# Staggering the start addresses of TensorE's operands in a fused layernorm, gated FFN, power-series branch and quantized linear layer

**Trace summary.** One profiled execution on the slowest core, in us unless ns is written; L12 is line 12 of the kernel. 1 busy time (PEld: TensorE's weight loads), 2 busy tenths in 40 slices (PEclk: granted clock), 3 DMA queues, 4 the chain that ended last, 5 costly groups with the idle time before them and its releaser, 6 DMA issues.

```text
span 72.7 us, 1195 instructions; the slowest of 8 cores (72.1 to 72.7 us)
## 1 busy us (share of the span) xinstructions
PE 67.9 (94%) x435; PEld 58.6 (81%) x435; DVE 55.8 (77%) x103; ACT 36.4 (50%) x67; POOL 7.6 (10%) x17
## 2 busy tenths in 40 slices
PE   4994999999999999999999999999999999999950
PEld 1311799999998999898999999898888888878940
DVE  0059898759776999999989596699899997378730
ACT  6200895575649797795959192835603800304000
POOL 4014006400000000000000000000000000803600
PEclk9999999999999999999999999999999999999999
DMA  0899989999978999999999860000000000000052
GB/s 5 272 164 260 309 276 334 334 337 290 394 256 301 382 317 386 318 338 342 325 326 254 272 168 0 0 0 9 0 0 0 0 0 0 0 0 0 0 217 72
DMA packets 5189, 13.18 MB, mean 181 GB/s; under 512 B 576, under 2 KB 832, under 8 KB 5056
## 3 DMA queue, kind: packets, MB, share of 16 engines
q1 hardware_dynamic: 5184, 13.11, 57.4%
HBM read 12.59 MB, written 0.52 MB: 180 GB/s over the span
## 4 chain that ended last, share of the span: by engine, by line
PE 87%; DMA 6%; DVE 3%; SPq 1%; issue 0%
PE gu_bank L432 39%; PE sum_bank L410 32%; PE gu_bank L540 8%; DMA X<-x 6%; PE gu_bank L451 2%; PE turn_bank L417 2%; PE sum_bank L451 2%; DVE bn L582 1%; PE gu_bank L417 1%; DVE out_sb L744 1%; SPq L250 1%; DVE xhat L699 0%; PE gu_bank L425 0%; PE turn_bank L484 0%; DVE mean_var L584 0%
## 5 line engine op out<-in xcount | busy, mean ns | idle before, releaser
L432 PE MATMUL gu_bank<-xT_hi,gu_w 128*128 128x256 f32 x160 | 23.4, 280 | 0.0
L432 PEld LDWEIGHTS gu_bank<-xT_hi,gu_w 128*128 128x128 f32 x160 | 21.2, 188 | 0.6
L410 PE MATMUL sum_bank<-down_w,hT 128*128 128x512 f32 x60 | 15.4, 392 | 0.0
L432 PE MATMUL gu_bank<-xT_lo,gu_w 128*128 128x256 f32 x80 | 12.6, 279 | 0.0
L610 DVE TENSOR_TENSOR gu_w<-gu_raw,gu_w 128x1024 fp32r<-128x1024 f32 x9 | 11.0, 1221 | 1.9 <-ACT gu_w L318 1.9
L410 PEld LDWEIGHTS sum_bank<-down_w,hT 128*128 128x128 f32 x60 | 10.7, 188 | 1.9
L432 PEld LDWEIGHTS gu_bank<-xT_lo,gu_w 128*128 128x128 f32 x80 | 10.7, 188 | 0.0
L410 PE MATMUL sum_bank<-fuse_w,rT 128*128 128x512 f32 x42 | 10.1, 392 | 0.0
L318 ACT ACTIVATE gu_w<-gu_raw 128x1024 fp32r<-128x1024 f32 x9 | 9.4, 1049 | 0.0
L410 PEld LDWEIGHTS sum_bank<-fuse_w,rT 128*128 128x128 f32 x42 | 7.8, 188 | 1.6
L300 ACT ACTIVATE xT_hi<-turn_bank 128x256 fp32r<-128x256 f32 (+1 forms) x4 | 2.0, 492 | 13.1 <-PE turn_bank L417 13.1
(11 more groups left out here) (69 smaller groups left out, 75.7 us busy)
## 6 DMA issues: line engine op xcount, KB each, us to landing
gu_raw<-pairs SPq DMA_DIRECT2D x11, 512.0 KB, 11.0
third_raw<-thirds SPq DMA_DIRECT2D x11, 256.0 KB, 10.2
gu_raw<-first SPq DMA_DIRECT2D x4, 256.0 KB, 5.9
q_val<-q_w SPq DMA_DIRECT2D x1, 1024.0 KB, 10.8
gu_raw<-branch SPq DMA_DIRECT2D x1, 515.5 KB, 7.9
X<-x SPq DMA_DIRECT2D x2, 256.0 KB, 3.8
q_zero<-q_zeros SPq DMA_DIRECT2D x1, 256.0 KB, 11.8
q_scale<-q_scales SPq DMA_DIRECT2D x1, 256.0 KB, 12.3
```

What stands on the lines that cost most here:

```text
L410: mm = pe.matmul(ps, a, b, start=(first and j == 0), stop=(last and j == len(pairs) - 1))
L432: mm = pe.matmul(gu_bank[s % GU_BANKS][:, half * T:(half + 1) * T], gu_w[:, s % GU_SLOTS, part, col:col + P], xT[:, k, :], start=(first an ...
```

**Old kernel.**

| what | value |
|---|---|
| time, median of 3 runs | 74.44 us (74.31 to 75.54) |
| time of the profiled execution | 74.44 us |
| its span on the slowest core (core 6) | 72.7 us (cores: 72.1 to 72.7) |
| TensorE matmul / weight load busy | 67.9 us (94%) / 58.6 us (81%) |
| VectorE / ScalarE / GpSimd busy | 55.8 us (77%) / 36.4 us (50%) / 7.6 us (10%) |
| granted TensorE clock, mean | 0.995 to 1.000 of full speed on every core |
| DMA | 13.18 MB, mean 181 GB/s |

**Reference program.**

```python
def _L0_attn_ref(hidden_states, ...):
    approx_up = hidden_states @ up_w.T                  # up_w, gate_w: (128, 512)
    delta = hidden_states @ gate_w.T - local_point
    neg_factor = jnp.where(delta > 0, 1.0, -1.0)
    delta_abs = jnp.abs(delta)
    log_delta = jnp.log(delta_abs)
    keep = delta_abs <= 2.5
    approx_out = approx_up @ local_approx_output.T
    for idx in range(6):
        m = idx + 1
        dterm = jnp.exp(log_delta * m - discount_factor[idx])
        if m % 2 == 1: dterm = dterm * neg_factor
        tmp = dterm * approx_up
        if m > 4: tmp = tmp * keep
        approx_out = approx_out + tmp @ fuse_weight[:, :, idx].T   # (512, 128) for each of 6 powers
    ffn_out = silu(hidden_states @ ffn_gate_w.T) * (hidden_states @ ffn_up_w.T) @ ffn_down_w.T  # F = 1248
    return approx_out + ffn_out

def _L0_ffn_ref(x, qweight, scales, zeros, bias):
    w = ((qweight.reshape(-1, 32) - zeros) * scales).reshape(512, 512)
    return jnp.einsum('bsi,oi->bso', x, w) + bias

x = hidden_states                                        # (4, 512, 512) fp32
x = x + _L0_attn_ref(_layernorm(x), ...)
x = x + _L0_ffn_ref(_layernorm(x), ...)
```

**Change tried.** The free dimension of four buffers gets other pitches, in floats (32 floats are 128 bytes). In `gu_w` a slot begins 8 floats further (mod 32) than the slot before, the gate half at 4 and the up half at 8 floats past the slot's start, and the high and low parts a multiple of 32 apart. In `fuse_w` power m begins at 4m floats (mod 32), both parts alike. In `hT` slot f begins at 8f, both parts alike. A slot of `gu_raw` grows from 1031 to 1056 floats. So the two halves of a weight slot, and neighbouring powers, no longer lie in one run: the 1024-element copies and subtractions of ScalarE and VectorE become accesses of 2 runs of 512. `down_w`, `rT`, `xT_hi`, `xT_lo` and `q_split` keep their layout, but those allocated behind `gu_raw` begin at another address. No instruction is added or taken away.

```diff
 H_SLOTS = 3
 GU_BANKS = 4
 DOWN_LAG = 2
+
+
+LINE = 32
+GU_LEAD, GU_HALF_PITCH, GU_PART_PITCH, GU_SLOT_PITCH = 4, 512 + 4, 33 * LINE, 66 * LINE + 8
+FUSE_PITCH, FUSE_PART_PITCH = 512 + 4, 113 * LINE
+H_PITCH = 512 + 8
 BRANCH_STEP = 2
 
 
@@ -81,18 +87,18 @@
 
         xT_hi = sb("xT_hi", [P, K, T], F32R)
         xT_lo = sb("xT_lo", [P, K, T], F32R)
-        gu_raw = sb("gu_raw", [P, GU_RAW_SLOTS, RAW_W], F32)
+        gu_raw = sb("gu_raw", [P, GU_RAW_SLOTS, -(-RAW_W // LINE) * LINE], F32)
         third_raw = sb("third_raw", [P, THIRD_RAW_SLOTS, H], F32)
-        gu_w = sb("gu_w", [P, GU_SLOTS, 2, GUW], F32R)
+        gu_w = sb("gu_w", [P, GU_SLOTS * GU_SLOT_PITCH + LINE - 3 * 8], F32R)
         down_w = sb("down_w", [P, DOWN_SLOTS, 2, H], F32R)
-        fuse_w = sb("fuse_w", [P, 2, POWERS, H], F32R)
+        fuse_w = sb("fuse_w", [P, 2 * FUSE_PART_PITCH], F32R)
         q_val = sb("q_val", [P, K, H], F32)
         q_zero = sb("q_zero", [P, H], F32)
         q_scale = sb("q_scale", [P, H], F32)
         q_split = sb("q_split", [P, 2, K, H], F32R)
         silu_gate = sb("silu_gate", [P, 2, T], F32)
         h = sb("h", [P, 2, T], F32)
-        hT = sb("hT", [P, H_SLOTS, 2, T], F32R)
+        hT = sb("hT", [P, LINE * -(-H_SLOTS * H_PITCH // LINE)], F32R)
         power = sb("power", [P, POWERS, T], F32)
         kept = sb("kept", [P, T], F32)
         delta = sb("delta", [P, T], F32)
@@ -198,6 +204,23 @@
         def parts_with(i, k):
             return [p for p, (tile, k0, ks, _) in enumerate(SECOND) if tile == i and k0 <= k < k0 + ks]
 
+        def gu_part(s, part):
+
+            at = GU_LEAD + (s % GU_SLOTS) * GU_SLOT_PITCH + part * GU_PART_PITCH
+            return gu_w[:, at:at + 2 * GU_HALF_PITCH].rearrange("p (h n) -> p h n", h=2)[:, :, 0:H]
+
+        def raw_halves(slot):
+            return gu_raw[:, slot, 0:GUW].rearrange("p (h n) -> p h n", h=2)
+
+        def fuse_part(part, m, n):
+
+            at = part * FUSE_PART_PITCH + m * FUSE_PITCH
+            return fuse_w[:, at:at + n * FUSE_PITCH].rearrange("p (m n) -> p m n", m=n)[:, :, 0:H]
+
+        def h_part(f, part):
+            at = (f % H_SLOTS) * H_PITCH + part * T
+            return hT[:, at:at + T]
+
         def token_tile(i):
             return slice(i * P, (i + 1) * P)
 
@@ -227,7 +250,7 @@
                         sp.wait_ge(point_copied, 1)
                         sp.wait_ge(minus_disc_ready, 1)
                 if i == BRANCH_STEP:
-                    sp.dma_start(gu_raw[:, slot, :], branch[:, :]).then_inc(gu_loaded[slot], 16)
+                    sp.dma_start(gu_raw[:, slot, 0:RAW_W], branch[:, :]).then_inc(gu_loaded[slot], 16)
                 else:
                     sp.dma_start(gu_raw[:, slot, 0:GUW], pairs[i - 2 - (i > BRANCH_STEP), :, :]) \
                         .then_inc(gu_loaded[slot], 16)
@@ -304,23 +327,23 @@
             def half_gu_hi(i, half):
                 act.wait_ge((half_loaded, gu_loaded)[half][i], 16)
                 cols = slice(half * H, (half + 1) * H)
-                act.activation(gu_w[:, i, 0, cols], gu_raw[:, i, cols], ACT.Copy).then_inc(gu_hi, 1)
+                act.activation(gu_part(i, 0)[:, half, :], gu_raw[:, i, cols], ACT.Copy).then_inc(gu_hi, 1)
 
             def split_gu(i):
                 act.wait_ge(gu_loaded[i % GU_RAW_SLOTS], 16 * (i // GU_RAW_SLOTS + 1))
                 if i < STEPS:
                     if i >= GU_SLOTS:
                         act.wait_ge(gu_done, i - GU_SLOTS + 1)
-                    dst = gu_w[:, i % GU_SLOTS, 0, :]
+                    dst = gu_part(i, 0)
                 else:
                     m = 1 + 2 * (i - STEPS)
-                    dst = fuse_w[:, 0, m:m + 2, :].rearrange("p m n -> p (m n)")
-                act.activation(dst, gu_raw[:, i % GU_RAW_SLOTS, 0:GUW], ACT.Copy).then_inc(gu_hi, 1)
+                    dst = fuse_part(0, m, 2)
+                act.activation(dst, raw_halves(i % GU_RAW_SLOTS), ACT.Copy).then_inc(gu_hi, 1)
 
             def split_third(s):
                 act.wait_ge(third_loaded[s % THIRD_RAW_SLOTS], 16 * (s // THIRD_RAW_SLOTS + 1))
                 if s == BRANCH_STEP:
-                    dst = fuse_w[:, 0, 0, :]
+                    dst = fuse_part(0, 0, 1)[:, 0, :]
                 else:
                     f = chunk_of(s)
                     dst = down_w[:, f % DOWN_SLOTS, 0, :]
@@ -353,7 +376,7 @@
                     src = h[:, f % 2, :]
                 if f >= H_SLOTS:
                     act.wait_ge(down_done, f - H_SLOTS + 1)
-                act.activation(hT[:, f % H_SLOTS, 0, :], src, ACT.Copy).then_inc(h_hi, 1)
+                act.activation(h_part(f, 0), src, ACT.Copy).then_inc(h_hi, 1)
 
             def split_power(m):
                 if m == 0:
@@ -427,9 +450,9 @@
 
             def half_term(s, half, part, xT, first, last):
 
+                weights = gu_part(s, part)[:, half, :]
                 for k in range(K):
-                    col = half * H + k * P
-                    mm = pe.matmul(gu_bank[s % GU_BANKS][:, half * T:(half + 1) * T], gu_w[:, s % GU_SLOTS, part, col:col + P], xT[:, k, :],
+                    mm = pe.matmul(gu_bank[s % GU_BANKS][:, half * T:(half + 1) * T], weights[:, k * P:(k + 1) * P], xT[:, k, :],
                                    start=(first and k == 0), stop=(last and k == K - 1))
                 return mm
 
@@ -449,7 +472,7 @@
 
                 for k in ks:
                     mm = pe.matmul(first_bank[i][:, 0:2 * P], xT[:, k, token_tile(i)],
-                                   gu_w[:, 0, part, 2 * k * P:2 * (k + 1) * P],
+                                   gu_part(0, part)[:, 2 * k // K, 2 * k % K * P:(2 * k % K + 2) * P],
                                    start=(first and k == ks[0]), stop=(last and k == ks[-1]))
                 return mm
 
@@ -510,7 +533,7 @@
                 if i == 0:
                     pe.wait_ge(h_lo, f + 1)
                     pe.wait_ge(third_lo, step_of(f) + 1)
-                return into_sum(i, hT[:, f % H_SLOTS, 0, token_tile(i)], hT[:, f % H_SLOTS, 1, token_tile(i)],
+                return into_sum(i, h_part(f, 0)[:, token_tile(i)], h_part(f, 1)[:, token_tile(i)],
                                 down_w[:, f % DOWN_SLOTS, 0, :], down_w[:, f % DOWN_SLOTS, 1, :],
                                 f == 0, last)
 
@@ -522,7 +545,7 @@
                     else:
                         pe.wait_ge(gu_lo, gu_lo_count(STEPS + (m - 1) // 2))
                 into_sum(i, rT[:, m, 0, token_tile(i)], rT[:, m, 1, token_tile(i)],
-                         fuse_w[:, 0, m, :], fuse_w[:, 1, m, :], False, False)
+                         fuse_part(0, m, 1)[:, 0, :], fuse_part(1, m, 1)[:, 0, :], False, False)
 
             def linear(n, hook=None):
                 i, c, w = OUT_PARTS[n]
@@ -597,23 +620,23 @@
             def half_gu_split(i, half):
                 dve.wait_ge(gu_hi, gu_hi_count(i, half))
                 cols = slice(half * H, (half + 1) * H)
-                dve.tensor_tensor(gu_w[:, i, 1, cols], gu_raw[:, i, cols], gu_w[:, i, 0, cols].bitcast(F32),
+                dve.tensor_tensor(gu_part(i, 1)[:, half, :], gu_raw[:, i, cols], gu_part(i, 0)[:, half, :].bitcast(F32),
                                   ALU.subtract).then_inc(gu_lo if i else first_gu_lo, 1)
 
             def split_gu(i):
                 dve.wait_ge(gu_hi, gu_hi_count(i))
                 if i < STEPS:
-                    hi, lo = gu_w[:, i % GU_SLOTS, 0, :], gu_w[:, i % GU_SLOTS, 1, :]
+                    hi, lo = gu_part(i, 0), gu_part(i, 1)
                 else:
                     m = 1 + 2 * (i - STEPS)
-                    hi, lo = (fuse_w[:, part, m:m + 2, :].rearrange("p m n -> p (m n)") for part in range(2))
-                dve.tensor_tensor(lo, gu_raw[:, i % GU_RAW_SLOTS, 0:GUW], hi.bitcast(F32), ALU.subtract) \
+                    hi, lo = fuse_part(0, m, 2), fuse_part(1, m, 2)
+                dve.tensor_tensor(lo, raw_halves(i % GU_RAW_SLOTS), hi.bitcast(F32), ALU.subtract) \
                     .then_inc(gu_lo, 1)
 
             def split_third(s):
                 dve.wait_ge(third_hi, s + 1)
                 if s == BRANCH_STEP:
-                    hi, lo = fuse_w[:, 0, 0, :], fuse_w[:, 1, 0, :]
+                    hi, lo = fuse_part(0, 0, 1)[:, 0, :], fuse_part(1, 0, 1)[:, 0, :]
                 else:
                     slot = chunk_of(s) % DOWN_SLOTS
                     hi, lo = down_w[:, slot, 0, :], down_w[:, slot, 1, :]
@@ -638,8 +661,7 @@
             def split_h(f):
                 dve.wait_ge(h_hi, f + 1)
                 src = turn_bank[0][:, 0:T] if f == 0 else h[:, f % 2, :]
-                dve.tensor_tensor(hT[:, f % H_SLOTS, 1, :], src,
-                                  hT[:, f % H_SLOTS, 0, :].bitcast(F32), ALU.subtract).then_inc(h_lo, 1)
+                dve.tensor_tensor(h_part(f, 1), src, h_part(f, 0).bitcast(F32), ALU.subtract).then_inc(h_lo, 1)
 
             def branch_delta():
```

**Outcome.** Run time went up by 1.4%.

The changed kernel is slower: 1.0137 times the kernel before, 95% interval 1.0076 to 1.0199. Its lowest time is 74.96 us against 74.12. The medians over all runs (75.53 us changed, 75.86 us before) can't be set against each other, since both hold executions of up to 82 us in which the chip ran slower (the changed kernel's four near 82 us had two to four cores at a granted clock of 0.84); the ratio leaves those out. The profiled execution took 75.13 us, with a span of 73.3 us (cores 72.4 to 73.3; before 72.1 to 72.7).

A forecast was written before the change was run, and what follows sets the result against it. The prediction took TensorE to bound the kernel where the change acts; its likeliest terms summed to 0, with perhaps 0.2 us gained, giving 74.2 us, 8 times in 10 between 72.6 and 75.1.

The forecast's parts named there:

- a sum of 0: Whole kernel: the likeliest case added up to no change in time, giving 74.2 us.
- the perhaps 0.2 us gained: Whole kernel: a possible gain of 0.2 us named beside the likeliest case of 0.
- That TensorE bounds the stretch and everything else only matters if late: From 30 to 40 us: TensorE busy all 10.00 us, preparation and DMA irrelevant unless late; only shorter matmul spacing pays.
- the start addresses of the pairs could stand at 0 in the sum: Operand pairs in gate-up (weights, tokens), down and last layer: where they begin relative to the raw buffer; counted as 0.
- consecutive matmuls keep the same place: Gate-up: consecutive matmuls stay at one place within 128 bytes after the change anyway; likeliest effect 0.
- The fair chance given to a gain from addresses: Matmul spacing on TensorE: part of a possible gain got a fair chance; perhaps 0.2 us gained in all.
- The rival that two runs of 512 cost VectorE 155 ns each: VectorE's 12 subtractions: 1376 for 1221 ns, 1.9 us added, TensorE waiting, about 75.4 us; no separate chance stated.

**Why the prediction was wrong.**

The prediction was 74.2 us, between 72.6 and 75.1, from a sum of 0: the matmuls' spacing would not answer to where their operands begin. The 0, and the perhaps 0.2 us gained beside it, were the author's estimate; no run shows either, and in the traces the matmul stretch became 0.62 us longer. The kernel became 1.37% slower.

The main cause, outright: the spacing of fp32r matmuls in this kernel depends on where the operands begin in SBUF, in the powers on the distance, modulo 256 bytes, between the stationary operand's start and the moving operand's (226.7 ns at 0, 232 ns at 128). The kernel before had good distances at both costly places, and the change left them. The proof is in kernels without anything of the stagger. Moving `gu_w` alone by 32 bytes brought a gate-up step from 2.80 to 2.86 us and the matmul stretch from 58.17 to 58.79 us, 1.0059 times the time before. Moving `rT` alone by 128 bytes brought the 51 sums from 11.59 to 11.80 us. And with all raw slots padded, putting `gu_w` back at its old distance brought 2.88 back to 2.81 us and the whole kernel to 0.9995 times the time before. That it is the distance and not one operand's place is shown for the powers: with both operands moved together by 96 bytes they kept their spacing to 1 ns. In gate-up only `gu_w` was moved, never the tokens, so there it is argued from the powers.

- **That TensorE bounds the stretch and everything else only matters if late: right.** From 30 to 40 us it is busy 10.00 of 10.00 us before and after. The whole loss that the traces show, 0.62 us, is in the spacing of matmuls: 0.37 us in gate-up and down, 0.25 us in the 51 sums (twelve down matmuls and most of the powers).
- **That the start addresses of the pairs could stand at 0 in the sum: wrong, and this is the step that failed.** The rows before already held one shape at two prices. A 512-column matmul took 227 ns in the powers, whose two operands begin at the same place modulo 256 bytes, and 233 ns in the last layer, whose operands lie 32 bytes apart. The change itself bears this out: it put the last layer's operands at one place, and its first nine matmuls went from 2.10 to 2.06 us with 226 to 227 ns each at the end, while the powers, now staggered, went to 232. (Distance isn't all. In the kernel before, down is at distance 0 too, but its first five matmuls behind a gate-up step took 228 to 236 ns, and only from the sixth on 227; and the last nine sums, behind four transposes, took 231 ns on average.) The dear distances add 5 ns to the 227 of 512 columns and 3 ns to the 117 of 256.
- **That no effect was to be expected because consecutive matmuls keep the same place: wrong operand compared.** What counts in the powers is the stationary against the moving operand. With both halves and all slots at one place, 224 bytes from the tokens, a step took 2.80 us; at distance 0 it took 2.86, at 128 it took 2.88. Evenness is not enough.
- **The padding of the raw slots: put at nothing, without a word.** A slot went from 1031 to 1056 floats for a buffer that TensorE never reads, and the distance of `gu_w` from the tokens, which lie in front of it, went from 224 to 128 bytes. With this part alone the kernel took 1.0103 times the time before. The stagger of the weights then wins a part of it back (steps of 2.82 to 2.86 instead of 2.88 us) and loses 0.2 us in the powers and sums.
- **The fair chance given to a gain from addresses: wrong in sign, right that addresses matter.** They cost 0.62 us. No layout that was run went below 2.80 us for a gate-up step or 226.7 ns in the powers; only the part above was moved.
- **The rival that two runs of 512 cost VectorE 155 ns each: did not happen.** Its subtraction took 1222 ns against 1221, ScalarE's copy 1048 against 1049. This was the only way to a slower kernel that the prediction priced; the one that came had no place in it.
- **The size.** The traces give 0.32 us to the ten gate-up steps, 0.05 us to down in the steps and 0.25 us to the 51 sums. The amount could not be read from the rows before, but a direction could: the powers stood at the cheaper of the two prices seen for their shape, so staggering them had more to lose than to win. The measured time, 1.37% slower with 0.76% as the lower end of the interval, is compatible with 0.62 us (0.83%); the profiles show no cause for more.

The shares of the 0.62 us, each by one undoing: with `gu_w` put back at one good distance in the changed kernel the stretch lost 0.19 us. With the powers in one run at distance 0 it lost 0.19 us too. The remaining 0.24 us is what neither brought back. With `gu_w` put back, gate-up was still 0.11 us and down in the steps 0.06 us above the kernel before; with the powers put back, the 51 sums were still 0.07 us above it, and nearly all of that lies in the twelve down matmuls ahead of the powers, which took 231 to 236 ns, where the last seven of them had taken 227. The stagger of `hT` is in both kernels and would fit, but no run undid `hT` alone.

Two things stay open. The first is why a distance costs: the runs show the spacing of the matmuls at each distance, and none measured the weight loads and the matmuls apart. The second is memory: with equal places, some gate-up steps took 2.83 and later ones 2.80 us when `hT` was staggered between them, and at distance 0 the kernel before has 227 ns in one run of powers and 231 ns on average behind four transposes. So distance alone does not give each stretch; what came before plays in.

**What to carry to other kernels.**

When TensorE is busy without a gap at full clock, divide the length of a piece of the chain by its matmuls and compare equal shapes with each other: two prices for one shape (here 227 and 232 ns, or 117 and 120 ns) say that something may be won or lost by placement. Look first at what runs ahead of each piece, since the same operands took 227 ns in the middle of a run and 231 ns behind four transposes. Then list the start of every stationary and moving operand modulo 256 bytes before any change of a buffer's size, also of buffers that TensorE does not read, since they push the ones behind them. Try a spacer before a stagger: one operand moved as a whole changes one distance; a stagger visits good and bad ones in turn. Here it came out between them in gate-up (2.82 to 2.86 us a step against 2.80 and 2.88) and as dear as the bad one in the powers (231 to 232 ns).

**What the runs showed of the hardware that was not expected.**

- The start of fp32r operands in SBUF changes the matmul's rate, at a granted clock of 0.995 to 1.000 and in all eight cores alike. For 256 columns: 117 ns (distance 224 bytes modulo 256) and 119 to 120 ns (0 and 128), with `gu_w` alone moved. For 512 columns, in the powers: 226.7 ns at 0, and 232 ns on average at 128.
- The best distance is not the same for both shapes: 0 is the best that was seen for 512 columns (226.7 ns) and a bad one for 256 (119 ns, against 117 at 224).
- The period is not 128 bytes: `rT` moved by exactly 128 took the powers from 226.7 to 232 ns, and back. A distance of 256 bytes modulo 1024 (the powers realigned in the changed kernel) gave the same 226.7 ns as one of 0.
- In the powers ahead of the transposes the times between starts repeat within 2 ns on all eight cores, though the cores start up to 0.9 us apart, which speaks against DMA traffic and the other engines as the cause; and a gate-up step of the kernel before takes 2.80 us with the DMA running as well as after it ends at about 43 us. How a pattern is entered can differ: with the stagger but unpadded raw slots, gate-up took 28.39 us on three cores and 28.46 us on the other five.
